# Attention scores in three pieces, half of the shared down products moved to the end, the last routers in one run, and the expert word kept in a register

## The edit

Four parts.

1. **Scores.** Units run query block by query block: u = 0, 1 are block 0 of both pairs, u = 2, 3 block 1. Part 0 of `scores` does units 0 and 1 together, in the two halves of bank 0; parts 1 and 2 do units 2 and 3 in banks 1 and 2. There are three calls a round, so unit 3's matmul comes ahead of `turn_probs(2)`, `project_kv` and `values`. DVE waits for both matmuls of part 0 ahead of unit 0, and at every unit for the `exps` of the same unit a round ago (before: at unit 0 alone). `turn_probs(0)` takes block 0 of all four heads, 1 and 2 the two key blocks of query block 1.
2. **Between.** PE starts `shared_up(0, ·)` ahead of the rank matmuls of the next-to-last sequence. DVE starts that router ahead of `norm`, spreads it round the layernorm, and runs ten pieces of the last router with nothing between. ACT issues the keeping of `x1` (two transfers) itself, ahead of `gate_exps` and of its weight load; SP's weight loads follow one another. SP waits for the tables first, reads the first two rows' addresses, and then waits for the scatters. `sh_a` holds all blocks, and only the eight tiles `SH_NOW` get their down product here.
3. **Slots.** The word is read at k = 1 and 5, after `gate_up`, for `down` alone, and is kept from one loop pass to the next in a register (`word_back`).
4. **Final.** Ahead of the results PE makes the down products of the eight tiles `SH_LAST` and adds `x_sum` there, in the bank in which the rows are then summed. PE sums ten tiles, DVE adds six. Statistics, roots and scaling go in groups of 4, 4, 4, 2 and 2 tiles; stores stay pairs. `ey` and `y_three` move to other buffers, to make room.

```diff
-        SCORES = [S_BANK[0], S_BANK[1], S_BANK[2], S_BANK[1]]
+        SCORES = [S_BANK[0][:, 0:SEQ], S_BANK[0][:, SEQ:2 * SEQ], S_BANK[1], S_BANK[2]]
...
+            def scores(b, par, h, g, part):
+                first = 16 * b + 4 * g
+                if part == 0:
+                    if g == 0:
+                        pe.wait_ge(qk_packed[par], 96 * (h + 1))
+                    need(pe, biased, 2 * (first - 3) + 2)
+                    for pair in range(2):
+                        pe.matmul(SCORES[pair], q_pack[par][:, 2 * g + pair, 0:P], k_pack[par][:, g, :, 0:P],
+                                  start=True, stop=True).then_inc(scores_ready, 1)
+                else:
+                    pair = part - 1
+                    need(pe, biased, 2 * (first + 2 + pair - 4) + 2)
+                    pe.matmul(SCORES[2 + pair][:], q_pack[par][:, 2 * g + pair, P:2 * P], k_pack[par][:, g, :, :],
+                              start=True, stop=True).then_inc(scores_ready, 1)
...
+                need(dve, probs_ready, 2 * (unit - 4) + 2)
-                need_apart(dve, scores_ready, unit + 1, passed)
+                need_apart(dve, scores_ready, unit + (2 if u == 0 else 1), passed)
...
             values(last_b, 1, 1)
             project_out(last_b, 1)
-            ranks(last_b - 1, 0)
             shared_up(0, 0)
             shared_up(0, 1)
+            ranks(last_b - 1, 0)
             turn_x1(last_b, 1)
+            gate(last_b, 1)
             shared_up(1, 0)
-            gate(last_b, 1)
-            shared_down(0)
             shared_up(1, 1)
...
             shared_up(2, 1)
-            shared_down(1)
+            shared_down(0)
+            shared_up(3, 0)
...
-            shared_up(3, 0)
             shared_up(3, 1)
+            shared_down(1)
             shared_down(2)
             shared_down(3)
...
+            act.wait_ge(x1t_copied, BATCH)
+            act.dma_start(x1T_all[:, :, last_b * SEQ:BATCH * SEQ], x1T[1][:]).then_inc(x1_kept[1], 16)
+            act.dma_start(x_sum[:, 2 * last_b:2 * BATCH, :], x1[last_b % ROW_BUFS]).then_inc(x1_kept[1], 16)
             gate_exps(last_b)
...
             b = BATCH - 1
+            router_piece(b - 1, 0, 0)
             norm(b, 1, 1)
+            for piece in range(1, 6):
+                router_piece(b - 1, 0, piece)
             ln_stats(b, 1, b // 2)
             ln_moments(b)
+            for piece in range(6, 10):
+                router_piece(b - 1, 0, piece)
             ln_apply(b, 1, b // 2)
+            for piece in (10, 11):
+                router_piece(b - 1, 0, piece)
             shared_act(0, 0)
             shared_act(0, 1)
+            for piece in range(10):
+                router_piece(b, 1, piece)
             shared_act(1, 0)
+            for piece in (10, 11):
+                router_piece(b, 1, piece)
             shared_act(1, 1)
+            shared_act(2, 0)
...
+                if turn.exists(k, -1):
+                    if (k - 1) % PACKED == 0:
+                        held["word"] = experts_of(turn.turn * (UNROLL // PACKED) + (k - 1) // PACKED)
+                    last = expert_in(held["word"], k - 1)
...
+                if k == UNROLL - 1 and turn.slot is None and turn.next is None:
+                    pe.reg_mov(word_back, held["word"])
...
+            for i in (0, 1, 6, 7, 2, 3, 4, 5):
+                t = SH_LAST[i]
+                if i == 2:
+                    for k in range(UNROLL - 4, UNROLL):
+                        pe.wait_ge(ey_ready[k], SLOTS // UNROLL)
+                down_tile(t, f_source(t), False)
+                pe.matmul(f_source(t), ident, x_sum[:, t, :], start=False, stop=False)
+            for n, t in enumerate(F_SUMMED):
+                to = f_source(t)
+                if n >= 8:
+                    pe.wait_ge(f_done, F_SUMMED[n - 8] + 1)
+                    pe.matmul(to, ident, x_sum[:, t, :], start=True, stop=False)
                 pe.wait_ge(rows_loaded[t % UNROLL], y_in(t))
...
+F_GROUPS = ((0, 4), (4, 8), (8, 12), (12, 14), (14, 16))
+F_SUMMED = (0, 2, 4, 5, 7, 9, 10, 12, 13, 15)
+F_ADDED = tuple(t for t in range(TILES) if t not in F_SUMMED)
+SH_LAST = F_SUMMED[:8]
+SH_NOW = tuple(t for t in range(TILES) if t not in SH_LAST)
```

More of the change, by code:

```diff
@@ L620, in _ @@
             project_kv(0, 0, True, True)
-            for u in range(4):
-                scores(0, 0, 0, 0, u)
+            for part in range(3):
+                scores(0, 0, 0, 0, part)
             pe.wait_ge(cst_loaded, 16)
@@ L940, in _ @@
+            final_apply(len(F_GROUPS) - 1)
         @block.vector
```

253 lines of the change are left out of this document (123 added, 130 removed).

## What the kernel has to compute

```
q = (x @ Wq.T) as 4 groups x 4 heads of 16;  k, v = (x @ Wk.T), (x @ Wv.T) as 4 groups of 16
attn = softmax(q k / 4 + bias)      # causal, bias = -slope_h * sqrt(i - j)
x = layernorm(x + (attn v) @ Wo.T)
scores = sigmoid(x @ gate_w.T)      # 32 experts in 8 groups: best 4 groups, then best 6 experts
w = chosen scores / their sum * 2.5
y = sum over the 6 experts of w_e * (silu(x w11_e.T) * (x w33_e.T)) @ w22_e.T
shared = (silu(x sw1.T) * (x sw3.T)) @ sw2.T
out = layernorm(x + y + shared)
```

## Where the time went without the edit

| | |
|---|---|
| three runs | 562.99, 565.51, 566.81 us (median 565.51) |
| profiled execution | 565.8 us, its span 564.0 us |
| mean granted TensorE clock | 0.942 of 2.4 GHz |
| attention | 0 to about 245 us |
| between | about 245 to 303 us |
| slots | about 303 to 512 us |
| final | about 512 to 564 us |

### One profiled run, no edit

The page is one execution under the profiler, slowest core; times in us unless marked ns, Lnnn a source line. Parts: engine busy times, 40 slices in busy tenths (PEclk is TensorE's granted clock), DMA queues, the critical chain, the costliest instruction groups (busy, mean ns, idle before and its releaser), DMA issues.

```text
span 564.0 us, 12967 instructions
## 1 busy us (share of the span) xinstructions
PE 459.8 (82%) x3190; PEld 377.7 (67%) x3191; DVE 378.2 (67%) x1745; ACT 321.9 (57%) x1093; POOL 226.4 (40%) x244
## 2 busy tenths in 40 slices
PE   4366779797968787767997999999999999992972
PEld 3254557575756555534556999898989898991761
DVE  4036385969697878974636677776767777772696
ACT  1059698878888979814102555555555555552133
POOL 0000000070716253477550657656566666563000
PEclk9669898889999989989999999999999999997897
DMA  4569659896978833289953555545455555523992
GB/s 130 125 221 269 153 139 267 228 273 164 242 170 234 203 103 102 77 307 416 416 198 82 168 153 166 160 145 168 139 154 158 156 160 158 143 63 121 420 409 95
DMA packets 67996, 107.92 MB, mean 191 GB/s; under 512 B 9189, under 2 KB 55018, under 8 KB 66416
## 3 DMA queue, kind: packets, MB, share of 16 engines
q1 hardware_dynamic: 54016, 75.15, 46.5%
q0 software_dynamic: 10752, 26.13, 14.0%
q10 hardware_dynamic: 3184, 6.13, 2.9%
HBM read 64.03 MB, written 43.33 MB: 190 GB/s over the span
## 4 chain that ended last, share of the span: by engine, by line
PE 55%; DVE 19%; DMA 10%; ACT 8%; issue 5%; SPq 2%; DVEq 0%; POOLq 0%; ACTq 0%; POOL 0%
PE bank L698 21%; PE bank L707 11%; DVE s_neg L980 5%; PE bank L688 5%; PE bank L637 5%; ACT probs L800 5%; DMA k_scratch<-k_lo 3%; PE bank L478 3%; DMA k_pack<-k_scratch 3%; PE bank L646 2%; PE bank L541 2%; ACT pT L811 2%; DMA xt<-xT 1%; DMA x1T_all<-x1T 1%; DVE ey_all L1339 1%
## 5 line engine op out<-in xcount | busy, mean ns | idle before, releaser
L1383 POOL DMA_INDIRECT routed<-rows,position x96 | 93.5, 974 | 194.5 <-DVE position L1144 166.9
L1393 POOL DMA_INDIRECT expert_out<-ey_all,out_row x128 | 130.1, 1017 | 93.4 <-issue 64.0
L800 ACT ACTIVATE probs<-s_neg,m_neg 128x128 f32<-128x128 f32 (+1 forms) x256 | 114.1, 450 | 38.1 <-DVE m_neg L980 37.9
L980 DVE CUSTOM_DVE_ANT_0 s_neg<-bank,bias_sb 128x128 f32<-128x128 f32 (+1 forms) x256 | 79.6, 351 | 54.7 <-PE bank L510 53.5
L898 ACT ACTIVATE eg<-bank 128x128 f32<-128x128 f32 x128 | 35.6, 278 | 88.9 <-PE bank L698 88.3
L707 PE MATMUL bank<-expert_w,ea 128*128 x256 | 78.8, 390 | 1.7 <-DVE ea L1296 0.6
L698 PEld LDWEIGHTS bank<-xgT,xn 128*128 128x128 f32 x512 | 66.5, 191 | 9.2 <-issue 5.6
L698 PE MATMUL bank<-xgT,xn 128*128 128x128 f32 x512 | 68.1, 276 | 3.6 <-issue 3.0
L510 PE MATMUL bank<-k_pack,q_pack 128*128 128x256 f32 (+1 forms) x128 | 58.3, 464 | 15.2 <-DMA k_pack<-k_scratch 12.6
L905 ACT ACTIVATE ey_all<-bank,pick 128x256 f32<-128x256 f32 x128 | 60.0, 469 | 1.8 <-DVE out_row L1309 1.5
L811 ACT ACTIVATE pT<-bank 128x512 f32<-128x512 f32 x96 | 55.8, 583 | 0.0
(11 more groups left out here) (160 smaller groups left out, 812.2 us busy)
## 6 DMA issues: line engine op xcount, KB each, us to landing
xg<-routed SPq DMA_DIRECT2D x128, 137.5 KB, 2.1
expert_w<-expert_out SPq DMA_DIRECT2D x16, 768.0 KB, 14.4
expert_w<-expert_weights SPq DMA_DIRECT2D x9, 1024.0 KB, 17.7
q_pack<-q_scratch SPq DMA_DIRECT2D x32, 256.0 KB, 5.0
routed<-empty SPq DMA_DIRECT2D x8, 550.0 KB, 12.8
k_pack<-k_scratch SPq DMA_DIRECT2D x16, 256.0 KB, 7.1
expert_w<-expert_weights ACTq DMA_DIRECT2D x3, 1024.0 KB, 13.5
xt<-xT SPq DMA_DIRECT2D x9, 256.0 KB, 7.8
```

Source lines behind the costliest of these rows:

```text
L800: act.activation(probs[g % 2][qb][:, 2 * pair + r, :], s_neg[u][:, r, 0:n], ACT.Exp, bias=m_neg[:, u, r:r + 1], scale=-1.0, accum_out=row_ ...
L980: dve.tensor_tensor_reduce(out=s_neg[u][:, r, 0:n], in0=SCORES[u][:, n * r:n * r + n], in1=bias_sb[:, REP * g + 2 * pair + r, SEQ - n:SEQ] ...
L1383: pool.indirect_dma_start(routed, bass.IndirectOffsetOnAxis(ap=position[b % ROW_BUFS][:, t, j:j + 1], axis=0), rows[b % ROW_BUFS][:, t, :] ...
L1393: pool.indirect_dma_start(expert_out, bass.IndirectOffsetOnAxis(ap=out_row[:, k:k + 1], axis=0), ey[k], None, bounds_check=TOKENS * TOPK - ...
```

## Expected

Bounds: PE, DVE and ACT in turn in attention, PE's path up to the slots (POOL close behind), PE in the slots, DVE behind transfers last. 0 + 8.3 + 4.2 + 2.9 = 15.4 us off gave 550.3 us, range 544.5 to 556.

## On the chip

The edit saved 2.8% of the run time.

The changed kernel took 549.48 us (549.26 to 549.93) against 564.50 us (562.99 to 566.81) for the kernel before: a ratio of 0.972, 95% interval 0.969 to 0.975. The forecast was 550.3 us with bounds of 544.5 and 556.0. The profiled execution took 549.26 us with a span of 547.4, against 565.8 and 564.0: 16.6 us less span.

The account below looks back on a forecast made before the run.

Parts of the forecast that it names:

- Attention, 0 (-3.5 to +2.6): Attention: same work, bound still going round PE, DVE and ACT, so 0 gained; from 3.5 us faster to 2.6 us slower.
- (a): Attention: unit 3 reaches ACT before `project_kv`, 0.5 to 0.8 us a body come off, 546 us in all; chance 16%.
- (e): Attention: new waits on ACT's exponentials hold DVE; at 0.8 us a round, 572.7 us in all; chance 3%.
- slot 0 sooner by 10.0 less 1.7 of clock: Between attention and slots: POOL becomes the bound, slot 0 starts 10.0 us sooner, low clock costs 1.7: 8.3 us gained.
- rival (b): Between attention and slots: late scatters hold the start of the slots, gain 5.0 instead of 8.3 us, 553.6; chance 13%.
- my own bound: Between attention and slots: gain only 5.0 us if last scatters land late beside weights filling the queues, or PE waits longer.
- 7.5 us of PE's path: Between attention and slots: the eight down tiles taken out are worth 7.5 us of PE's path.
- Slots, 4.2: Slots: word reads at seven openings go, 0.7 us for five and 0.35 for two, 4.2 us gained; bounds 1.7 to 7.2.
- Rival (c): Slots: the jump back, not the reads, is the 1.24 us; slots gain 1.7 us, 552.8 in all; chance 13%.
- Final, 2.9: Final stage: PE's deferred products are covered, DVE no longer comes late, 2.9 us gained; bounds 0.5 to 4.5.
- Rival (d): Final stage: DVE takes tiles in order, held by PE's sums; gain only 0.5 us, 552.7 in all; chance 8%.
- The earlier start that only makes PE wait: Start of the slots: PE waits some 3 to 6 us for rows, its clock falls, 1.7 us of gain given back.

Follow-up runs that it names:

- the later weights: Changed kernel with its last three weight loads (3 MB) issued by ScalarE behind its copies of the rows of slots 0 and 1: 549.98 us, ratio 0.975.

## Afterwards

### Why the prediction was right

**Attention, 0 (-3.5 to +2.6).** As far as it can be told, right: with the scores alone attention ends within 0.3 us of where it did in the profile of before. The last `project_out` starts at 242.5 to 243.6 us in the three profiles with the old rest of the kernel and at 237.5 to 243.9 in ten of the eleven with the new one (the eleventh has a changed last body). The 2.87 us of the first comparison lie inside that spread, and 2.47 of them ahead of the first score matmul, in a wait for a transfer which no part of the change touches; the kernel before has this matmul at 31.45 in one profile and at 29.62 in the other. The rest of the spread is mostly the last body's: 18.0 to 18.2 us in four of the ten, with a granted clock of 0.50 to 0.55 from 236 to 240 us, and 15.8 to 16.0 at full clock in the other six. The ten have a mean of 240.9, so some 2 us may be real; the scores are not shown to be their cause, and what is stays open. Rivals (a) and (e), attention faster or slower by the new waits, have nothing for them. What the forecast did not see is that the scores alone lose 3 to 4 us elsewhere, or by the clock; no run shows whether they cost anything within the whole change.

**Between, slot 0 sooner by 10.0 less 1.7 of clock.** Found: 10.5 sooner, but 2.87 of it lie ahead of the last `project_out`, and the stage itself gave 7.65. That the 10.0 came out so nearly is in part luck. The mechanism held: `position` early (8 us, forecast 5), POOL's 4.73 us of waiting gone (4.0 forecast, 4.1 found between the starts of the last 24 and the last 12 scatters: 20.1 and 16.0 us), PE free first and then waiting, rows the new bound, half clock at slot 0. Two sizes were off and hid one another. POOL ended sooner than forecast (last scatter at 283.48, not 286.5) by the 2.9 us of attention. And the rows were asked for 4.9 us behind POOL's end, where the forecast had 2.6 (the 3.0 of the earlier trace rows less 0.4 for the address read), since the weights still filled the queues; that is rival (b) in part, 2.3 us of it. Where the weights were not moving it was 1.7 to 2.1 us in six profiles with the early read and 2.7 to 3.0 in three without, so by this comparison the read was worth nearly 1 us and the weights cost nearly 3. I had kept's distance although my own bound named the cause. The clock cost less: 2.05 in place of 1.13 us for the first product, 0.9 us, and in the second profile of the changed kernel 1.62 in place of 1.06 for the second as well, 1.5 us, against 1.7 charged.

**What the gain was made of** is where I argued too simply. I gave 7.5 us of PE's path to the deferred tiles. They were needed for the argument that PE would end ahead of POOL, and the run with all tiles back shows that they were not needed for the time: 0.7 us, inside the noise. The order took out PE's waits on the ranks and sums and the half clock behind them, and that alone brings PE's end within 1 us of the rows.

**Slots, 4.2.** Found 3.39 with about 0.9 us of clock in them, so 4.3; and 4.3 us when the word alone was put back. The value between two straight reads and the whole opening was the right one. Rival (c) is out. But the stall that was left, VectorE's own read, stood in the trace of before as well, as a step of 1.95 us (356.57 to 358.52 in the chain) in the middle of a loop pass, behind the same 0.72 us of VectorE, and I did not look for it; it is worth more (5.0 us of the slots) than the one the change removes.

**Final, 2.9.** Found 2.86, all behind the last sum, with DVE's last statistics at the end of PE's last sum. The 10.4 us of deferred work on PE (497.63 to 507.99) are covered by the loads but for 0.7 us at most (40.38 against 39.66 with the tiles back, inside the spread of the other kernels). Rival (d) is out.

**The clock.** The earlier start that only makes PE wait gave part of the gain back: behind waits of 7.86 and 6.32 us the granted clock was 0.50 at slot 0 in the two profiles of the changed kernel. The runs with four or all tiles ahead of slot 0 did not show the fall there. In the final stage PE's clock was 0.50 from 516 to 521 us before, in an idle stretch of 10.8 us, and 1.00 from 497 to 516 with the deferred work; the last sum took 2.86 us in both, so no time is shown to hang on it. The Trainium skill says in "TensorE: Matmul & The Clock Gate", Part 1: The HAM clock gate, that the slow clock is the default and that activity lifts it, and the trace agrees in these places. Not every such wait was followed by a fall: behind the same 3.44 us the clock stayed full in one execution of the kernel before and fell in another.

### What to carry to other kernels

When two chains end together at a stage's border, price an edit by taking it back on top of the others, not by its length: here eight tiles of 0.95 us were worth 0.7 us in all, which is inside the noise, because a new order had already taken the time. Work that is put ahead of a stage for lack of another place (the weights) must be priced against what it stands before; moved in one piece it only moves its loss. In a loop that one engine bounds, look for each step longer than the others, and follow it to the engine that feeds it: a register read and a copy ahead of the one instruction that is waited for cost 5 us over 128 slots, and moving the copy by one slot removed it.

### What the runs showed of the hardware that I had not expected

- The same wait of 3.44 or 3.45 us on PE was followed by full clock in one execution and by a granted clock of 0.50 in two others, of the same kernel among them (268.04 and 267.21). Half clock lasted some 5 us and cost 2.9 us. Waits of 2.73 and 4.40 us were followed by eight matmuls at 6.57 and 6.33 us in place of 3.67, and one of 2.27 us by a first slot product at 2.05 in place of 1.13.
- The rows were asked for 4.4 to 5.4 us behind POOL's end where weights still moved when it ended (five profiles, 218 to 415 GB/s from 284 to 286 us), and 1.7 to 2.1 us behind it where they had been through or not begun (six profiles, 75 GB/s in that stretch of the later weights). The three profiles without the early address read had 2.7 to 3.0 us, with the weights through.
- Three loads of 1 MB in one piece delayed row transfers of 137.5 KB each, which take 2.2 us alone, until PE had waited 1.9, 3.4 and 5.5 us in three kernels, in the first six slots.
- A register read on VectorE left it idle for 0.72 us with no wait that the profile shows; on PE the second reads and their places cost 4.3 us in seven openings, 0.6 us each.
